# Rows of expert tiles loaded in 32 by 32 blocks and turned on VectorE in place of TensorE's two transposes

**Profiler page.** One profiled execution on the slowest core, in us unless ns is written; L12 is line 12 of the kernel. 1 busy time (PEld: TensorE's weight loads), 2 busy tenths in 40 slices (PEclk: granted clock), 3 DMA queues, 4 the chain that ended last, 5 costly groups with the idle time before them and its releaser, 6 DMA issues.

```text
span 1332.9 us, 24339 instructions
## 1 busy us (share of the span) xinstructions
PE 1202.5 (90%) x7150; PEld 910.9 (68%) x7151; DVE 682.5 (51%) x2053; ACT 608.0 (46%) x1564; POOL 559.8 (42%) x538
## 2 busy tenths in 40 slices
PE   8999989788998999999999985526999999999996
PEld 5544444356666677777777654525999999999995
DVE  5822041268788788888888776841222222222121
ACT  2333323246666566656666565632334333333431
POOL 0000002777777777777777700770212122121221
PEclk9999999879999899999999886557999999999998
DMA  6324354455555555455455403395566565665652
GB/s 246 163 98 164 119 218 154 114 137 135 143 137 135 138 134 142 135 135 136 133 140 135 131 15 127 116 364 200 169 188 186 170 197 168 189 185 171 197 168 47
DMA packets 76643, 205.88 MB, mean 154 GB/s; under 512 B 15614, under 2 KB 42614, under 8 KB 64912
## 3 DMA queue, kind: packets, MB, share of 16 engines
q1 hardware_dynamic: 45744, 134.52, 29.2%
q0 software_dynamic: 30816, 70.31, 21.6%
HBM read 158.59 MB, written 46.19 MB: 154 GB/s over the span
## 4 chain that ended last, share of the span: by engine, by line
PE 61%; DVE 11%; ACT 3%; issue 2%; DMA 1%; SPq 1%; DVEq 0%; POOL 0%; ACTq 0%; POOLq 0%
PE psum L1439 59%; DVE arena L879 2%; DVE arena L890 1%; PE psum L1707 1%; DVE arena L869 1%; SPq L522 1%; ACT arena L1379 1%; DMA expert_rows<-arena 1%; DVE arena L1033 1%; ACT arena L1308 1%; DVE arena L1024 1%; DVE arena L1021 1%; PE psum L1659 1%; DVE arena L872 0%; DMA arena<-expert_rows 0%
## 5 line engine op out<-in xcount | busy, mean ns | idle before, releaser
L1439 PE MATMUL psum<-arena 128*128 (+8 forms) x6579 | 1138.9, 319 | 66.3 <-DVE arena L890 30.0
L1439 PEld LDWEIGHTS psum<-arena 128*128 128x128 f32 (+4 forms) x6579 | 847.8, 174 | 322.7 <-issue 191.1
L573 POOL DMA_INDIRECT arena<-node_rows,idx_i x416 | 413.2, 993 | 138.3 <-issue 126.1
L593 POOL DMA_INDIRECT out<-arena x56 | 86.5, 1545 | 340.0 <-DVE arena L1226 276.5
L1424 ACT ACTIVATE arena<-psum,arena 128x128 f32<-128x128 f32 x448 | 126.6, 372 | 196.1 <-PE psum L1439 195.9
L1223 DVE TENSOR_TENSOR arena<-psum,arena 128x256 f32<-128x256 f32 x56 | 23.8, 424 | 276.1 <-PE psum L1439 276.1
L1308 ACT COPY arena<-psum 128x792 f32 x104 | 85.2, 819 | 144.7 <-PE psum L1439 144.6
L879 DVE TENSOR_TENSOR arena<-arena 128x256 f32<-128x256 f32 x416 | 147.9, 416 | 2.0 <-ACT arena L1371 2.0
L1302 ACT ACTIVATE arena<-iota_r,ndl 128x128 f32<-128x128 f32 x416 | 132.3, 394 | 0.8 <-issue 0.8
L1267 ACT COPY arena<-psum 128x512 f32<-128x512 f32 x100 | 58.4, 588 | 118.0 <-PE psum L1439 118.0
L561 POOL MEMSET arena<- 128x7392 f32 x1 | 6.3, 6258 | 207.7 <-PE psum L1447 207.7
(11 more groups left out here) (240 smaller groups left out, 681.1 us busy)
## 6 DMA issues: line engine op xcount, KB each, us to landing
arena<-in_w SPq DMA_DIRECT2D x64, 1024.0 KB, 5.2
node_rows<-arena SPq DMA_DIRECT2D x24, 1056.0 KB, 3.9
arena<-local_destinations SPq DMA_DIRECT2D x52, 256.0 KB, 3.4
arena<-expert_rows SPq DMA_DIRECT2D x56, 134.0 KB, 2.1
arena<-node_rows,idx_i POOLq DMA_INDIRECT x416
arena<-item_runs SPq DMA_DIRECT2D x26, 128.0 KB
out<-arena SPq DMA_DIRECT2D x1, 3072.0 KB
arena<-in_x SPq DMA_DIRECT2D x4, 640.0 KB, 15.2
```

Source lines behind the costliest of these rows:

```text
L573: g.indirect_dma_start(out=ring[:, place(n, k), :], out_offset=None, in_=h_tab, in_offset=bass.IndirectOffsetOnAxis(ap=idx_i[:, i:i + 1], ...
L593: g.indirect_dma_start(out=out, out_offset=bass.IndirectOffsetOnAxis(ap=tok_u[:, par:par + 1], axis=0), in_=y_out[:, par], in_offset=None, ...
L1439: return t_.matmul(o, lhsT, rhs, start=first, stop=last, **kw)
```

**Timings so far.**

| | us |
|---|---|
| median of 3 runs (lowest, highest) | 1329.91 (1329.86, 1330.26) |
| the profiled execution's own time | 1334.63 |
| its span | 1332.9 |
| TensorE busy over the span | 1202.5 (90%) |
| VectorE busy | 682.5 (51%) |
| first load of rows issued in the expert part | 906.98 |
| end of the last output transfer's issue on GpSimd | 1325.6 |

**Computes.**

```python
xn = (xt - mu) * jax.lax.rsqrt(var + LN_EPS)
xe = xn[None, :, :] * ln_g[:, None, :] + ln_b[:, None, :]
h = jax.nn.gelu(jnp.einsum('end,edh->enh', xe, W1) + b1[:, None, :], approximate=False)   # D = 256, H = 1024
y = jnp.einsum('enh,ehd->end', h, W2) + b2[:, None, :]
y_tok = jnp.transpose(y, (1, 0, 2))
sel = jnp.take_along_axis(y_tok, top_idx[:, :, None], axis=1)
out = (weights[:, :, None] * sel).sum(axis=1)
```

**Modification.** The feature part of a tile's rows is no longer loaded as 128 rows of 1072 bytes. Eight loads a tile, each to 32 partitions, bring blocks of 32 rows by 32 features (128 bytes a run) into `xg_blocks`, such that one VectorE transpose of 128 by 256, which turns each 32 by 32 block in place, leaves the features on the partitions in `xg_turned`. A ninth load brings the remaining 12 floats of each row. VectorE's scale and shift read `xg_turned` in SBUF in place of PSUM. TensorE's two transposes a tile and their semaphore are gone.

```diff
-        xg = at(Z0, 4, XW)
+        xg = at(Z0, 4, XW - D)
         xgT = at(Z0 + 4 * XW, 2, KC, P)
+        xg_blocks = at(Z0 + 4 * XW + 512, 4, KC, P)
+        xg_turned = at(Z0 + 4 * XW + 1536, KC, P)
...
+        XG_LOADS = 4 * KC + 1
...
                     sp.wait_ge(tile_done, 4 * turn + n + 1)
-                    sp.dma_start(xg[:, n], x_rows[bass.ds(r_regs[n], P), :]).then_inc(xg_in[n], 16)
+                    for q in range(4):
+                        for c in range(KC):
+                            lo = c * P + 32 * q
+                            sp.dma_start(xg_blocks[32 * q:32 * q + 32, n, c].rearrange("i (a j) -> i a j", j=32),
+                                         x_rows[bass.ds(r_regs[n], P), lo:lo + 32].rearrange("(a i) j -> i a j", i=32)).then_inc(xg_in[n], 16)
+                    sp.dma_start(xg[:, n], x_rows[bass.ds(r_regs[n], P), D:XW]).then_inc(xg_in[n], 16)
                     sp.dma_start(w1_now[:, n].rearrange("p c f -> p (c f)"),
                                  w1[bass.ds(experts[n], 1)].rearrange("e p f -> p (e f)")).then_inc(w1_in[n], 16)
...
-            def copy_xT(i, par, e_reg):
-                dve.wait_ge(xgT_made, i + 1)
+            def turn_rows(i, slot, turn, e_reg):
+                par = slot % 2
+                dve.wait_ge(xg_in[slot], 16 * XG_LOADS * (turn + 1))
+                if not isinstance(i, int) or i:
+                    dve.wait_ge(xgT_copied, i)
+                step(v.transpose(xg_turned.rearrange("p c n -> p (c n)"), xg_blocks[:, slot].rearrange("p c n -> p (c n)")))
+                step.settle()
+                if not isinstance(i, int) or i >= 2:
+                    dve.wait_ge(f1_made, 2 * i - 2)
                 for a in range(KC):
-                    last = v.tensor_scalar(xgT[:, par, a], psum[:, 0, a * P:(a + 1) * P], ln_cols[:, 0, bass.ds(e_reg, 1), a],
+                    last = v.tensor_scalar(xgT[:, par, a], xg_turned[:, a], ln_cols[:, 0, bass.ds(e_reg, 1), a],
                                            ln_cols[:, 1, bass.ds(e_reg, 1), a], ALU.mult, ALU.add)
                 last.then_inc(xgT_copied, 1)
...
                     if n < 2 or more:
-                        copy_xT(4 * turn + n + 2, n % 2, experts[n + 2])
+                        turn_rows(4 * turn + n + 2, (n + 2) % 4, turn + (n + 2) // 4, experts[n + 2])
                     finish(4 * turn + n, n, experts[n])
...
-            def turn_rows(i, slot, turn):
-                pe.wait_ge(xg_in[slot], 16 * (turn + 1))
-                if not isinstance(i, int) or i:
-                    pe.wait_ge(xgT_copied, i)
-                for a in range(KC):
-                    last = t_.transpose(psum[:, 0, a * P:(a + 1) * P], xg[:, slot, a * P:(a + 1) * P], ident)
-                last.then_inc(xgT_made, 1)
-
...
                 for n in range(4):
-                    if n < 2 or more:
-                        turn_rows(4 * turn + n + 2, (n + 2) % 4, turn + (n + 2) // 4)
                     if n < 3 or more:
                         hidden(4 * turn + n + 1, (n + 1) % 4, turn + (n + 1) // 4)
```

More of the change, by code:

```diff
@@ L357, in gps_layer @@
         tile_done = sem("tile_done")
-        xgT_made, xgT_copied, f1_made, h_act, f2_made = map(
-            sem, ("xgT_made", "xgT_copied", "f1_made", "h_act", "f2_made"))
+        xgT_copied, f1_made, h_act, f2_made = map(sem, ("xgT_copied", "f1_made", "h_act", "f2_made"))
         y_free = sem("y_free")
@@ L1223, in finish @@
                 step(v.tensor_tensor(y_b2, psum[:, 5 + par, 0:D], b2_all[:, bass.ds(e_reg, 1), :].rearrange("p a d -> p (a d)"), ALU.add))
-                step(v.tensor_copy(tok_u[:, par:par + 1], xg[:, slot, D + X:D + X + 1]))
+                step(v.tensor_copy(tok_u[:, par:par + 1], xg[:, slot, X:X + 1]))
                 step.settle()
-                v.tensor_scalar(y_out[:, par], y_b2, xg[:, slot, bass.ds(e_reg + D, 1)], None, ALU.mult).then_inc(tile_done, 1)
+                v.tensor_scalar(y_out[:, par], y_b2, xg[:, slot, bass.ds(e_reg, 1)], None, ALU.mult).then_inc(tile_done, 1)
                 dve.wait_ge(tile_done, i + 5)
@@ L1238, in _ @@
             for n in range(2):
-                copy_xT(n, n, first[n])
+                turn_rows(n, n, 0, first[n])
             with dve.Fori(0, FT // 4 - 1) as turn:
-                step.enter(turn, 8)
+                step.enter(turn, 12)
                 turn_of_four(turn, True)
@@ L1741, in _ @@
             pe.wait_ge(tiles_ready, 1)
-            turn_rows(0, 0, 0)
-            turn_rows(1, 1, 0)
             hidden(0, 0, 0)
```

**Outcome.** Change in run time: -0.46%.

| | before | after |
|---|---|---|
| median of 5 runs, us (lowest, highest) | 1329.86 (1327.17, 1330.26) | 1323.10 (1321.44, 1326.62) |
| ratio, 95% interval | | 0.9954 [0.9937, 0.9971] |
| profiled execution's own time, us | 1334.63 | 1326.62 |
| its span, us | 1332.9 | 1324.9 |

The change is faster by 6.8 us by the medians and by 8.0 us by the two profiled executions, in which the expert part starts at the same place (first load issued at 906.98 us before, 906.97 us after).

A forecast was written before the change was run, and what follows sets the result against it. TensorE was taken to set the pace in the expert part, 7.25 us a tile. Removing 56 transpose pairs (-12.3 us) and a later start (+3.5 us) gave about -9 us: 1321 us, range 1317 to 1338 us.

The forecast's parts named there:

- 5.2 us for the ten issues of a tile's loads: SyncE in the expert part: 0.52 us from one issue to the next, ten a tile, where two took about 1 us.
- The forecast's way to a slower kernel, near 1375 us: Block loads take SyncE 0.8 us each or more; loading sets the pace, about 8 us a tile, 42 us over; slower 0.24.
- 18 ns a packet: Small loads early in the kernel: 847 packets, 260 bytes on average, took 15.4 us of engine time.
- The forecast's bound of 5.6 us of transfers a tile: Expert part's 16 transfer engines: 4.3 us used now plus about 1.3 us for a tile's 1152 packets, at most.
- 3.5 us ahead of the first tile: First weights are issued behind eight more loads, 4.2 us later; 3.5 us counted, since the first tile also waited for others.
- -12.3 + 3.5: Expert part: 56 transpose pairs of 0.22 us taken off TensorE, plus the start's cost; about -9 us in all.

**Why the prediction was right.**

**The main cause.** The gain is TensorE's time for two transposes a tile, and nothing else; 3.67 us of it are lost once, at the start. In the expert part TensorE ran without a gap before, 0.22 us of transposes and 7.03 us of matmuls a tile. From the first tile's result (the product with its gate) to the last, the other 55 tiles take in the trace of the changed kernel 382.93 us in place of 394.63 us, 11.70 us less. With two unread transposes put back on TensorE beside the block loads, they took 394.64 us again and the kernel 1335.69 us; with the transposes left out of the kernel before and nothing in their place (the rows not turned), they took 382.93 us and the kernel 1317.75 us. Of the pairs 53 stood in this stretch, so each costs 0.22 us whichever way the rows come, and the loads by blocks with VectorE's turn cost nothing in the steady part.

**The loads keep up, by a margin of 1.5 us.** The forecast gave SyncE 5.2 us for the ten issues of a tile's loads. It took 5.5 us: its waits for a free slot leave 77.5 / 52 = 1.49 us of 7.03 us. The forecast's way to a slower kernel, near 1375 us, was that a block load would cost SyncE 0.8 us or more; its issue took 0.32 us and the next followed 0.5 us after it began. That this was the right limit to fear was shown by issuing the block loads twice: the chain became SyncE's issues alone, a tile took 9.5 us and the kernel 1465.1 us (one run), while the loads' transfers took 54.8% of the engines.

**Small packets are cheap in time, if dear by the byte.** The forecast took 18 ns a packet from the small loads at the kernel's beginning; doubling the block loads gave 17 ns for a packet of 128 bytes. The forecast's bound of 5.6 us of transfers a tile held: the engines' mean share was 0.75 of 7.03 us, 5.3 us. The Trainium skill, page "DMA: Bandwidth & Descriptors", section "Bandwidth", calls transfers under 64 KB "descriptor-dominated", beside a table of transfers that GpSimd issues. The trace agrees for these block loads of 16 KB, which SyncE issues: 17 ns for 128 bytes is 7.5 GB/s an engine, where two of the fullest microseconds at the start of the changed kernel's expert part, most of their bytes weights, show 418 and 442 GB/s over 16 engines, 26 to 28 GB/s each. It costs nothing here because the engines had room.

**The start.** The forecast counted 3.5 us ahead of the first tile, because its weights are issued behind eight more loads, 4.2 us later, and the first tile had waited for other loads before. The first result came 3.67 us later. The first hidden matmul came 3.32 us later, released by weights that were issued 4.07 us later. The size was right, but the first tile's weights are not the whole of the cause, so the close agreement is partly luck. With the weights issued ahead of the rows, the first hidden matmul came only 1.28 us earlier and then waited for the rows, whose way (nine issues, landing, turn and copies) ended 8.9 us after the first load was issued; the first result came only 0.64 us earlier. Even the 1.28 us stand beside a scatter of single traces: with the two unread transposes put back and the changed kernel's loads as they are, that matmul started 0.57 us earlier as well. In that trace TensorE then waited 0.54 us for the second tile's weights, which it needs before the first tile's output; they were issued 10.17 us after the first load, as in the changed kernel, and 1.66 us after it in the kernel before. So close behind the first tile's weights stand the second tile's loads: 20 issues in place of 4 lie ahead of the first result. In the changed kernel's own trace the only wait of TensorE is that for the first weights, and which share of the 3.67 us each has is open.

**The sum.** Forecast -12.3 + 3.5, rounded to -9 us; the trace has -11.70 + 3.67 = -8.03 us. The pairs of transposes were counted 56 times, but three of them come before the first result, two of these where TensorE waited in any case. The medians differ by 6.8 us; the profiled executions took 4.8 and 3.5 us more than the medians before and after. The traces show one reason why executions scatter by such amounts: the expert part, whose loads were first issued at 906.97 us in the profiled execution of the changed kernel, began at 902.68 to 904.25 us in the traces of the four later kernels, with the work ahead of it unchanged. What sets that is open.

**VectorE.** Its turn of 128 by 256 took 0.45 us, and the two scale-and-shift operations 0.60 us from SBUF where they had taken 0.73 us from PSUM. Between 1028 and 1252 us VectorE was busy 61.8 us, 28%, after 48.3 us; no matmul waited for it. The Trainium skill, page "VectorE: DVE Perf Modes", section "The three transpose paths", says that VectorE's transpose gives a grid of 32 by 32 blocks, each turned by itself, and not a turn of 128 by 128. That is why the change needs eight loads a tile: they put each block where its turned form belongs. The trace shows the rest, one VectorE operation of 0.45 us in place of two matmuls.

**What to carry to other kernels.**

Work taken off an engine that runs without a gap is worth its own time times the number of repeats, if what takes its place stays within the period: here 0.22 us times 53, at the price of eight more issues a tile and 3.7 us once. When one load becomes many, compare the issuing engine's time a tile (0.53 to 0.55 us an issue here) with the period first, then the transfers' engine time, and look at what stands behind them in the same queue before the first result, the second tile's loads too. A part of a loop that hides everything in its steady state still shows its whole length once, ahead of the first turn.

**What the runs showed of the hardware beyond what was expected.**

- Starting TensorE earlier after an idle stretch did not give back all of the time here. With the weights first the matmuls began 8.93 us after the first issue in place of 10.21 us, but ran at a granted clock of 0.50 (1.2 GHz) for about 5.1 us in place of 3.3 us, before it went to 1.00 (2.4 GHz). The idle stretches ahead were 18.0 and 20.1 us. At 7 matmuls a microsecond in place of 12, the difference is worth about 0.8 us (an estimate), and 0.64 us of the 1.28 us was lost; that the clock took it is not shown by a run of its own.
- The queue of GpSimd's indirect adds showed a larger share in the changed kernel (16.6% after 11.6% between 1028 and 1252 us), with the same work, while the adds landed sooner (median 3.8 us in place of 5.7 us). It is not the number of loads: with the same block loads, but each tile's weights issued ahead of them, the share was 11.7% and the landing 5.3 us. So it goes with the order of the loads; that the adds run beside the blocks in the one order and beside the weights in the other would explain it, and is not shown. Nothing waited for this queue.
